# Scores and row maxima from 32-row tiles, one head a tile

**Profiler page.** How to read it: one execution, slowest core, us unless ns; L and a number is a source line. 1 busy time by engine, 2 the same in 40 slices (tenths; PEclk the granted TensorE clock), 3 DMA queues, 4 the chain that set the end, 5 groups by cost and what they waited for, 6 DMA issues and landing times.

```text
span 921.3 us, 17106 instructions
## 1 busy us (share of the span) xinstructions
PE 767.4 (83%) x4742; PEld 336.8 (37%) x4742; DVE 650.3 (71%) x1357; ACT 506.5 (55%) x1086; POOL 325.4 (35%) x537
## 2 busy tenths in 40 slices
PE   3669999987696999987877899998769699998775
PEld 2323333443343333343434233344244333323433
DVE  4996889555784888658587578955688678745454
ACT  4417776554433777654342577755434377776351
POOL 4401221623554112253355212152455511223366
PEclk9888999998999999999999899999999999999989
DMA  6130000010004000000001300001000200000001
GB/s 188 33 105 1 2 1 2 1 35 13 1 12 130 2 1 2 1 19 18 12 1 36 107 2 1 1 2 35 12 1 7 86 1 1 1 1 1 1 1 47
DMA packets 19723, 21.32 MB, mean 23 GB/s; under 512 B 2720, under 2 KB 17312, under 8 KB 19616
## 3 DMA queue, kind: packets, MB, share of 16 engines
q1 hardware_dynamic: 19616, 20.06, 7.2%
HBM read 11.67 MB, written 4.19 MB: 17 GB/s over the span
## 4 chain that ended last, share of the span: by engine, by line
PE 61%; issue 11%; DVE 10%; POOL 9%; ACT 5%; POOLq 0%; DMA 0%; SPq 0%; DVEq 0%; ACTq 0%
PE psF L564 15%; PE psF L541 13%; PE psA L520 12%; PE psF L630 7%; PE psX L602 3%; ACT probs L740 3%; DVE pmax L891 3%; PE psA L523 3%; POOL rs L1072 2%; POOL rt L1052 2%; PE psA L581 2%; PE psA L468 2%; POOL probs L1092 1%; POOL outb L1126 1%; DVE z L987 1%
## 5 line engine op out<-in xcount | busy, mean ns | idle before, releaser
L891 DVE TENSOR_REDUCE pmax<-psA 128x4 f32<-128x512 f32 x576 | 366.8, 683 | 88.7 <-PE psA L523 42.9
L740 ACT ACTIVATE probs<-psF 128x512 f32<-128x512 f32 (+3 forms) x768 | 329.6, 495 | 172.9 <-PE psF L541 171.6
L541 PE MATMUL psF<-qtb,kpad 128*128 128x512 bf16 (+3 forms) x768 | 230.8, 335 | 17.1 <-ACT probs L740 8.0
L520 PE MATMUL psA<-kpad,qta 128*128 128x512 bf16 x576 | 224.2, 395 | 20.7 <-DVE pmax L891 15.6
L1092 POOL TENSOR_SCALAR_AFFINE_SELECT probs<-probs 128x512 f32<-128x512 f32 x128 | 82.0, 641 | 325.7 <-ACT probs L740 325.4
L564 PE MATMUL psF<-probs,vones 128*32 128x512 f32 (+3 forms) x1152 | 123.4, 500 | 7.1 <-POOL probs L1092 7.1
L541 PEld LDWEIGHTS psF<-qtb,kpad 128*128 128x128 bf16 x768 | 72.9, 99 | 142.6 <-ACT probs L740 81.2
L520 PEld LDWEIGHTS psA<-kpad,qta 128*128 128x128 bf16 x576 | 56.6, 99 | 136.7 <-DVE pmax L891 86.9
L1050 POOL TENSOR_SCALAR ve<-mv 128x1 f32<-128x1 f32 (+1 forms) x104 | 21.4, 206 | 165.8 <-DVE mv L937 118.8
L1115 POOL TENSOR_TENSOR probs<-gt,probs 128x512 f16<-128x512 f32 x48 | 55.5, 1156 | 28.6 <-ACT probs L785 28.6
L1052 POOL TENSOR_TENSOR rt<-ve,neghalf 128x1 f32<-128x1 f32 (+1 forms) x104 | 61.3, 589 | 8.6
(11 more groups left out here) (100 smaller groups left out, 872.4 us busy)
## 6 DMA issues: line engine op xcount, KB each, us to landing
x_pre<-in_L_attn_x SPq DMA_DIRECT2D x8, 512.0 KB, 4.3
kpad<-ktall SPq DMA_DIRECT2D x64, 64.0 KB, 2.0
x_res<-in_L_attn_x SPq DMA_DIRECT2D x4, 1024.0 KB, 7.8
out<-outb SPq DMA_DIRECT2D x32, 128.0 KB, 1.7
probs<-in_L_ffn_w SPq DMA_DIRECT2D x2, 640.0 KB, 8.0
probs<-in_L_ffn_w SPq DMA_DIRECT2D x1, 704.0 KB, 9.4
wqkv<-in_L_attn_Wq SPq DMA_DIRECT2D x1, 256.0 KB, 4.7
wo<-in_L_attn_Wo SPq DMA_DIRECT2D x1, 256.0 KB, 8.3
```

The lines of the kernel that those rows point to most:

```text
L520: mm = nc.tensor.matmul(psA[:, bank, :], qta[:, g % 2, qi * P:(qi + 1) * P], kpad[:, g, :, j * P:(j + 1) * P], start=True, stop=(j < qi))
L541: nc.tensor.matmul(psF[:, U % S_BANKS, 0:CH - skip], kpad[:, g, h, j * P:(j + 1) * P], qtb[:, g % 2, c * CH + skip:(c + 1) * CH], start=Tr ...
L740: nc.scalar.activation(probs[:, Q % RING, h, 0:n], psF[:, U % S_BANKS, 0:n], ACT.Exp).then_inc(exp_done, 1)
L891: nc.vector.tensor_reduce(pmax[:, qi, :, j], psA[:, max_bank(g, u, banks)[0], :].rearrange("p (h k) -> p h k", h=GH), AX.X, ALU.max).then_ ...
```

**Old kernel.**

| what | value |
|---|---|
| measured, median of 3 | 921.45 us |
| the profiled execution, span | 921.3 us |
| PE busy | 767.4 us, 83% |
| DVE busy | 650.3 us, 71% |
| ACT busy | 506.5 us, 55% |
| POOL busy | 325.4 us, 35% |
| mean granted clock of TensorE | 0.959 |
| chain that ended last | PE 61%, issue 11%, DVE 10%, POOL 9%, ACT 5% |
| PE busy, 310 to 360 us (inside the head groups) | 48.52 of 50 us, clock 1.00 |

**Computes.**

```python
q = (x @ Wq + bq).reshape(B, T, 16, 16)      # k, v: 4 heads of 16
xq, xk = _apply_rope(q, cos, sin), _apply_rope(k, cos, sin)   # rounded to bf16
qk = einsum('bhtd,bhsd->bhts', xq, repeat(xk, 4))
qk = where(causal, qk, -inf)
attn = softmax(qk, axis=-1) * 256 ** (-0.5)
o = einsum('bhts,bhsd->bhtd', attn, repeat(v, 4)) @ Wo + bo
x = x + layernorm(o)
h = sigmoid(n @ quant(w1).T) * (n @ quant(w2).T)   # n = layernorm(x), 704 hidden
x = x + layernorm(h @ quant(w3).T)                 # quant: to -1, 0, 1
```

**Patch.**

- Keys are kept once for each 32-row strip (`krep`), without the zeros, which are no longer written at the start. Score and maxima products run over 32 rows, one head each, on that head's strip.
- A unit of maxima is one head's 512 columns: up to four key blocks of one query block, or of two query blocks in two pieces. In group 0 a step is one head in one bank; in groups 1 to 3 it is two heads in two banks, with one VectorE reduction over both, and two such pairs of banks in turn. `psX` becomes the fourth bank of `psA`.
- The mask of a diagonal block is a product over 32 rows and 128 columns for each head, from a table loaded at the start.
- The turned queries of groups 1 to 3 pass through the ring of three score banks in place of `psX`.
- `tok` holds the query blocks in another order (`ROW`), so that the partial maxima of a unit lie side by side.

```diff
-A_UNITS = [(qi, j) for qi in range(NT) for j in range(qi + 1)]
+
+
+ROW = {0: 0, 2: 1, 4: 2, 6: 3, 1: 4, 5: 5, 3: 6, 7: 7}
+
+
+UNITS = [([(3, 0, 4)], 8 * ROW[3]), ([(4, 0, 4)], 8 * ROW[4]), ([(5, 0, 4)], 8 * ROW[5] + 2),
+         ([(6, 0, 4)], 8 * ROW[6] + 3), ([(7, 0, 4)], 8 * ROW[7]), ([(7, 4, 4)], 8 * ROW[7] + 4),
+         ([(0, 0, 1), (2, 0, 3)], 8 * ROW[0] + 7), ([(4, 4, 1), (6, 4, 3)], 8 * ROW[4] + 7),
+         ([(1, 0, 2), (5, 4, 2)], 8 * ROW[1] + 6)]
 QUADS = [(c, j) for c in range(NC) for j in range(CB * (c + 1))]
-NA, NQ = len(A_UNITS), len(QUADS)
+NQ = len(QUADS)
+NU = len(UNITS)
+NA = NU * GH
+NP = NA // 2
+MAXIMA = [0] + [NA + NP * g for g in range(NG)]
+NM = MAXIMA[NG]
...
-    n = (g - 1) * NA + u
-    return n % A_BANKS, NA + max(0, n - A_BANKS + 1)
+    n = (g - 1) * NP + u
+    return 2 * (n % 2), NA + max(0, n - 1)
...
-        weave = [("max", g + 1, u) for u in range(NA)] + [("split", g + 1)]
+        weave = [("max", g + 1, u) for u in range(NP)] + [("split", g + 1)]
...
+def mask_tables():
+
+
+
+    r, n = np.arange(32)[:, None], np.arange(P)[None, :]
+    q, k = np.clip(n - 4 * r, -1, 3), n - 4 * r
+    left = np.where(q < 3, np.float32(2.0) ** (-33.0 * q - 6.0), 0.0)
+    right = np.where((k >= 0) & (k < 4), -np.float32(2.0) ** (33.0 * np.clip(k, 0, 3)), 0.0)
+    return np.ascontiguousarray(np.tile(np.stack([left, right], axis=1), (GH, 1, 1)).astype(np.float32))
...
-        psX = ctx.enter_context(nc.psum_tensor("psX", [P, CH], F32))
+        psX = psA[:, A_BANKS, :]
...
-        kpad = sb("kpad", [P, NG, GH, T], BF16)
+        krep = sb("krep", [P, NG, T], BF16)
...
-                        sp.dma_start(kpad[HR * h:HR * h + HR, g, h, :],
-                                     ktall[HR * g:HR * g + HR, :]).then_inc(kpad_in[g], 16)
+                        sp.dma_start(krep[HR * h:HR * h + HR, g, :],
+                                     ktall[HR * g:HR * g + HR, :]).then_inc(krep_in[g], 16)
...
+            def ring_slot(b, step):
+
+                n = PLACE[step]
+                if n < 2:
+                    pe.wait_ge(sig_done, FROM + b * NK)
+                elif n < S_BANKS:
+                    pe.wait_ge(gate_done, FROM + b * NK)
+                else:
+                    pe.wait_ge(exp_done, b * NR + (n - S_BANKS + 1))
+                return psF[:, n % S_BANKS, :]
+
             def turn_queries(b, g):
-
-                if g == 2:
-                    pe.wait_ge(z2_ready, FROM + b * NT)
-                pe.wait_ge(qtb_ready, b * NG + (g - 1))
-                turn_tokens(psX[:], GH * g).then_inc(qta_mm, 1)
+                turn_tokens(ring_slot(b, ("turn_queries", g)), GH * g).then_inc(s_mm, 1)
 
             def turn_queries_max(b, g):
 
                 pe.wait_ge(msplit, FROM + (b * NG + g) * 5 + 5)
-                if g == NG - 1:
-                    pe.wait_ge(qtb_ready, b * NG + g)
-                elif g > 0:
-                    pe.wait_ge(qta_ready, b * NG + (g + 2))
-                turn_tokens(psX[:] if g else psA[:, 0, :], GH * g).then_inc(qtb_mm, 1)
+                if g == 0:
+                    turn_tokens(psA[:, 0, :], 0).then_inc(qtb_mm, 1)
+                else:
+                    turn_tokens(ring_slot(b, ("turn_queries_max", g)), GH * g).then_inc(s_mm, 1)
+
+            def scores_of(g, unit, heads, bank):
+
+                pieces, _ = UNITS[unit]
+                diag = [qi == j + n - 1 for qi, j, n in pieces]
+                col, ends = 0, []
+                for i, (qi, j, n) in enumerate(pieces):
+                    for h in heads:
+                        rows = slice(HR * h, HR * h + HR)
+                        mm = nc.tensor.matmul(psA[:, bank + h - heads[0], col:col + n * P],
+                                              qta[rows, g % 2, qi * P:(qi + 1) * P],
+                                              krep[rows, g, j * P:(j + n) * P], start=(i == 0),
+                                              stop=(i == len(pieces) - 1 and not any(diag)))
+                    col += n * P
+                    ends.append(col)
+                for i in [i for i in range(len(pieces)) if diag[i]]:
+                    for h in heads:
+                        rows = slice(HR * h, HR * h + HR)
+                        mm = nc.tensor.matmul(psA[:, bank + h - heads[0], ends[i] - P:ends[i]], maskb[rows, 0, :],
+                                              maskb[rows, 1, :], start=False, stop=not any(diag[i + 1:]))
+                return mm
 
             def max_unit(b, g, u, banks=2):
 
-                qi, j = A_UNITS[u]
-                U = g * NA + u
                 bank, left = max_bank(g, u, banks)
                 if u == 0:
-                    pe.wait_ge(qta_ready, b * NG + (g + 1))
-                    pe.wait_ge(kpad_in[g], FROM + b * 16 * GH + 16 * GH)
-                if U == 0:
-                    pe.wait_ge(qta_ready, b * NG + 2)
+                    pe.wait_ge(krep_in[g], FROM + b * 16 * GH + 16 * GH)
+                    if g < 2:
+                        pe.wait_ge(qta_ready, b * 2 + (g + 1))
+                    else:
+                        pe.wait_ge(exp_done, b * NR + PLACE["turn_queries", g] + 1)
+                if g == 0 and u == 0:
+                    pe.wait_ge(qta_ready, b * 2 + 2)
                 if left > 0:
-                    pe.wait_ge(amax_done, FROM + b * NG * NA + left)
+                    pe.wait_ge(amax_done, FROM + b * NM + left)
                 if g == 1 and u == 0:
-                    pe.wait_ge(qtb_ready, b * NG + 1)
-                if g == 1 and u == A_BANKS - 1:
+                    pe.wait_ge(qtb_ready, b + 1)
+                if g == 1 and u == 1:
                     pe.wait_ge(z2_ready, FROM + b * NT)
-                mm = nc.tensor.matmul(psA[:, bank, :], qta[:, g % 2, qi * P:(qi + 1) * P],
-                                      kpad[:, g, :, j * P:(j + 1) * P], start=True, stop=(j < qi))
-                if j == qi:
-                    mm = nc.tensor.matmul(psA[:, bank, :].rearrange("p (h k) -> p h k", h=GH), identb[:],
-                                          maskb[:].rearrange("p (a k) -> p a k", a=1).to_broadcast([P, GH, P]),
-                                          start=False, stop=True)
+                if g == 0:
+                    mm = scores_of(g, u // GH, (u % GH,), bank)
+                else:
+                    mm = scores_of(g, u // 2, (2 * (u % 2), 2 * (u % 2) + 1), bank)
                 mm.then_inc(a_mm, 1)
 
             def score(b, g, qd, h):
 
                 c, j = QUADS[qd]
                 skip = max(0, j - CB * c) * P
-                U = (g * NQ + qd) * GH + h
                 if qd == 0 and h == 0:
-                    pe.wait_ge(qtb_ready, b * NG + (g + 1))
-                if U < 2:
-                    pe.wait_ge(sig_done, FROM + b * NK)
-                elif U < S_BANKS:
-                    pe.wait_ge(gate_done, FROM + b * NK)
-                else:
-                    pe.wait_ge(exp_done, b * NG * NQ * GH + (U - S_BANKS + 1))
-                nc.tensor.matmul(psF[:, U % S_BANKS, 0:CH - skip], kpad[:, g, h, j * P:(j + 1) * P],
-                                 qtb[:, g % 2, c * CH + skip:(c + 1) * CH],
...
+                rows = slice(HR * h, HR * h + HR)
+                bank = ring_slot(b, ("score", g, qd, h))
+                nc.tensor.matmul(bank[:, 0:CH - skip], krep[rows, g, j * P:(j + 1) * P],
+                                 qtb[rows, g % 2, c * CH + skip:(c + 1) * CH],
                                  start=True, stop=True).then_inc(s_mm, 1)
...
+            def turn_queries(b, g):
+                bank = ring_slot(b, ("turn_queries", g))
+                act.wait_ge(a_mm, FROM + b * NM + MAXIMA[g - 1])
+                nc.scalar.activation(qta[:, g % 2, :], bank.bitcast(BF16), copy).then_inc(exp_done, 1)
...
-            def clear_keys(g):
-                nc.scalar.activation(kpad[:, g, :, :].rearrange("p h t -> p (h t)").bitcast(F32),
-                                     zero[:].to_broadcast([P, GH * T // 2]), copy).then_inc(kpad_zero, 1)
...
             def max_unit(b, g, u, banks=2):
-                qi, j = A_UNITS[u]
-                U = g * NA + u
-                dve.wait_ge(a_mm, FROM + b * NG * NA + (U + 1))
+                bank = max_bank(g, u, banks)[0]
+                unit, heads, first = (u // GH, 1, u % GH) if g == 0 else (u // 2, 2, 2 * (u % 2))
+                place = UNITS[unit][1]
+                dve.wait_ge(a_mm, FROM + b * NM + MAXIMA[g] + (u + 1))
                 if u == 0:
                     dve.wait_ge(msplit, FROM + (b * NG + g) * 5)
-                nc.vector.tensor_reduce(pmax[:, qi, :, j],
-                                        psA[:, max_bank(g, u, banks)[0], :].rearrange("p (h k) -> p h k", h=GH),
+                nc.vector.tensor_reduce(pmax[:, first:first + heads, place:place + CB],
+                                        psA[:, bank:bank + heads, :].rearrange("p b (j k) -> p b j k", k=P),
```

(117 more changed lines are left out.)

18 lines of the change are left out of this document (9 added, 9 removed).

**After the run.** The edit cost 10.3% of the run time.

The changed kernel takes 1027.88 us (median of 6, 1012.81 to 1044.51) against 922.38 us for the kernel before (920.56 to 924.09). The ratio is 1.1028 (95% interval 1.0965 to 1.1092); three of the six executions, the profiled one of 1030.79 us among them, lie over 1.5% above the fastest and are left out of it, and the other three have a median of 1016.02 us. The forecast was 860 us, at most 912.

A forecast was written before the change was run, and what follows sets the result against it. The prediction took TensorE, taking its products in order, to bound the first three head groups; 65 us gained over 144 quads, less 8 us for switches, left a net gain near 60 us: 860 us, range 810 to 912.

The forecast's parts named there:

- the price of a product: On TensorE, a 512-column product every 0.21 us whatever its rows do, and a block of value products about 1 us.
- come level with ScalarE: In a quad, TensorE's work would fall to about 2.0 us, the same as ScalarE's 2.0 us on average.
- the quad that the sum began with: First three head groups: a full quad every 3.05 us, products filling 2.6 us, the rest waits for ScalarE and VectorE.
- The overlap, which the sum hoped for: In a quad, products on different strips overlap: maxima and mask 0.77 to about 0.4 us, scores 0.84 to perhaps 0.6.
- the 0.2 forecast: On VectorE, halving the number of reductions takes about 0.2 us from a quad.
- the sum took 0.45: Gain per quad in the first three groups: at most 0.4 to 0.5 us, counted as 144 x 0.45 = 65 us.
- The way named as the strongest to be slower: Strips do not overlap, 1,280 maxima products replace 704, every shape switch costs: about 935 us; chance of slower 0.11.
- The switches of tile shape: Last group and feed-forward part: 0.1 us for each of 20 exposed switches a batch, 8 us paid back.

**Why the prediction was wrong.**

The forecast was faster by 60 us, to 860 us, from a sum in which every product keeps its price at full clock. The kernel became slower by 105 us.

**The main cause is TensorE's granted clock.** With scores and maxima in 32-row strips its mean fell from 0.959 to 0.766 in the profiled executions, and in the first three groups of a batch from 0.98 to 0.67 (second batch). With the whole change kept but its products over all 128 rows again (full height), from zero-padded keys, the clock was 0.956 and the kernel took 939.39 us in place of 1027.88: 88.5 of the 105 us go with the 32-row products (76.6 of 92 us between the fastest executions). That it is the clock, more than the strips' own time, is shown by nearly equal work at both levels. In the changed kernel the first four quads of a group (a quad is a block of keys with four heads) take 11.08 us at clock 1.00 and 14.79 us at 0.59, and took 11.80 us before. In a kernel with a further full-height product ahead of each score, the same 188 products took 24.80 us at 1.00 and 42.34 us at 0.50.

**The step that failed is the price of a product.** The sum took 0.21 us for 512 columns "whatever its rows do", and about 1.00 us for a value block, the eight value products of a quad. That was read from rows at clock 1.00 and carried to a kernel whose clock was not asked about. At clock 0.50 an untouched value block takes 1.94 us in place of 1.07, so that TensorE, which was to come level with ScalarE, sets the pace again. A smaller error lies in the quad that the sum began with. It was taken to hold three units of maxima, 2.6 us of products and otherwise waits, but four maxima products and a mask stand between its value blocks, and TensorE was busy for all of its 3.05 us; the mean quad of such groups took 2.66 us (95.66 us for 36 in the second batch).

**The clock falls because of the rows, and needs no idle time for it.** With every strip product on the same 32 rows, so that none overlaps, TensorE was busy for 34.55 of 34.76 us in eight quads and its clock stayed at 0.50; with all rows it was busy for 18.54 of 19.87 us at 1.00. Over the whole span it was busy for 90% at a mean clock of 0.661, and the kernel took 1262.63 us; with all rows it was 81% at 0.956. The Trainium skill, in TensorE: Matmul & The Clock Gate, section "What's actually happening", says that the gate is set by how busy the engine has been recently. By that, the busier kernel should have had the higher clock; the traces here have it the other way round, so the busy share of a profile does not tell what the gate sees. Either half of the products at full height is enough to lift the mean clock: 0.924 with the scores, 0.927 with the maxima and masks.

**The overlap, which the sum hoped for, is there.** Products on different strips start 0.02 us apart, two value blocks at full clock come 2.40 us apart with a whole quad's work between them, where 2.55 to 2.65 was forecast and 3.05 stood before, and one reduction over two banks takes 1.221 us for twice 0.683, some 0.22 us a quad for the 0.2 forecast. The saving is not that large everywhere: the first four quads of a group gained 0.72 us together, 0.18 us a quad, where the sum took 0.45. The TensorEngine Tiling (Array Packing) page of the Trainium skill, section "Theoretical Speedup", allows 32-row tiles up to four times the rate; the trace shows three products, two of maxima and one of a score, started within 0.02 us. The way named as the strongest to be slower, that strips do not overlap and 935 us results, was therefore the wrong one. Its conditions did occur when all heads were put on one strip, and that took 1262.63 us, again by the clock; products that do not overlap and keep the clock, over all rows, took 939.39 us.

**The switches of tile shape were under-sized.** The forecast gave them 8 us in all, 0.1 us for each of 20 in a batch. One costs about that: at full clock, 0.31 us from a score in a strip to the next full-height product where it was 0.21 from a full-height score, and 0.37 in place of 0.22 on the way back. But the first four quads of the last group alone, where scores alternate with projections, take 23.25 us with scores in strips and 20.43 us with full-height scores, 2.8 us in each of three batches or 8.5 us. The Trainium skill, on the TensorEngine Tiling (Array Packing) page, section "Key Properties", says that changing the tiling mode drains the engine; the longer gaps agree with it. With the maxima at full height and the scores in strips, the mean clock was back at 0.927 and the kernel still took 976.59 us, 37 us more than with all rows. In the profiled executions 26 us of that lie in the last groups, and not all are switches: the clock was lower there too, 0.87 against 1.00 in those four quads of the second batch, which took 26.34 us in place of 23.25. At clock 1.00 in both, the first three groups of the first batch took 85.63 us with strips of scores among full-height maxima, and 83.18 us with all rows. With the scores at full height and the maxima in strips, 945.82 us, the first three groups gained 16.5 us over all rows, and the feed-forward parts, where strips meet full-height products, gave back 14.5, again at a somewhat lower clock.

**The remaining 16 us** (939.39 against 923.36 us, with all rows) belong to the rest of the change. Some 14 of them lie in the first three groups, where 1,280 products replace 704; 512 masks of 128 columns kept TensorE busy for 63.0 us in the whole execution, 128 masks of 512 columns for 50.8 us before. No run took the masks apart from the units, so this split is only argued.

What stays open is what exactly sets the level. With full-height products added between the strips the mean clock lay between 0.72 and 0.84 in four executions, and one and the same stretch ran at 0.50 in one batch and at 1.00 in another. In the changed kernel TensorE was busy for 3.02, 3.13 and 3.46 of 4 us in the three stretches before its clock fell at about 861 us, so idle time may add to the cause there; no run separates the two.

**What to carry to other kernels.**

Before splitting full-height products into row tiles, ask whether TensorE will keep its clock: price the new kernel at half clock as well, and look at the granted clock of the stretch first when the result is in. Here one half in tiles left the mean clock between 0.91 and 0.93, both halves brought it to between 0.75 and 0.79. Strips woven among full-height products gave back what their overlap gained, so try to put products of one tile shape together; no run here tested such an order.

**What was unexpected of the hardware.**

- The clock took two levels for the same instructions: 188 products in 24.80 us at 1.00 and in 42.34 us at 0.50, within one execution.
- A TensorE that was busy for 34.55 of 34.76 us stayed at clock 0.50 while its scores, maxima and masks used 32 rows; over all rows, with zeros in the added ones, the same eight quads ran at 1.00. Adding 768 full-height products to the changed kernel left the mean at 0.758 (0.766 without) in the profiled executions.
- The spread of the changed kernel's times, 1012.81 to 1044.51 us, is wide for this program (920.56 to 924.09 us before).
